# Two extra picked tiles an iteration in the first layer of a graph network, in place of one

### Which function is being tuned?

```python
h = gelu(edge_attr_6 @ kW1 + kb1)           # 6 -> 128, once for all four rounds
h = gelu(h @ kW2 + kb2)                     # 128 -> 128
w = (h @ kW3 + kb3).reshape(-1, 16, 16)
for i in range(4):
    msg = einsum('ei,eio->eo', nodes[src], w)
    agg = segment_sum(msg, dst, n) * inv_deg
    nodes = gelu(agg + nodes @ root_W[i] + root_b[i])
...
msg = einsum('ea,aoi,ei->eo', edge_attr_8, weight_matrix, h1[src])
out = relu(segment_sum(msg, dst, n) + bias)
```

### What does the change do?

Three places change. XF, the number of extra picked tiles an iteration in the first layer, goes from 1 to 2, so an iteration gathers 26 tiles in place of 27. The one-hots of the extra tiles (`compare_extra`) are made at step 1 of the first layer, not at step 3; in the other layers they stay at step 3. The split of the edge attributes into three pieces (`cut_attr6`) goes from step 4 to step 2.

```diff
-XF = 1
+XF = 2
...
                 def picked(layer, it, u):
-                    if u == 3:
+                    if u == (1 if first_layer(layer) else 3):
                         compare_extra(layer * NIT + it)
...
                     spread(0, it, u)
                     bias2(it * U + u + 1, u + 1)
                     half_steps(0, it, u, True)
-                    if u == 4:
+                    if u == 2:
                         dve.wait_ge(s_a6st, (it + 2) * (16 * PIECES))
                         cut_attr6(it + 2)
                     picked(0, it, u)
```

### What does the profiler show before the change?

One profiled execution on the slowest core, in us unless ns is written; L12 is line 12 of the kernel. 1 busy time (PEld: TensorE's weight loads), 2 busy tenths in 40 slices (PEclk: granted clock), 3 DMA queues, 4 the chain that ended last, 5 costly groups with the idle time before them and its releaser, 6 DMA issues.

```text
span 15221.0 us, 501386 instructions
## 1 busy us (share of the span) xinstructions
PE 14679.0 (96%) x173278; PEld 13831.3 (91%) x173278; DVE 9950.3 (65%) x29584; ACT 3675.0 (24%) x11155; POOL 11291.5 (74%) x11947
## 2 busy tenths in 40 slices
PE   7999999999999999999999999999999989999998
PEld 6888888888999999999999999999999988888887
DVE  6555566556666666666666666666666666666666
ACT  3444444442111111111111111111111123333332
POOL 6777777776777777767777776777777767777776
PEclk9999999999999999999999999999999999999999
DMA  4333333334444444444444444444444421111111
GB/s 114 105 103 103 103 105 103 103 105 101 92 91 93 91 93 91 92 94 92 92 92 92 92 92 94 93 91 92 92 92 92 91 65 25 24 24 24 24 25 30
DMA packets 1500390, 1260.61 MB, mean 83 GB/s; under 512 B 656602, under 2 KB 1068369, under 8 KB 1499949
## 3 DMA queue, kind: packets, MB, share of 16 engines
q1 hardware_dynamic: 1117378, 1159.83, 26.5%
q0 software_dynamic: 381856, 98.43, 10.1%
q10 hardware_dynamic: 1072, 1.25, 0.0%
HBM read 979.53 MB, written 278.73 MB: 83 GB/s over the span
## 4 chain that ended last, share of the span: by engine, by line
PE 79%; POOL 9%; issue 7%; DVE 4%; DMA 2%; DVEq 0%; POOLq 0%; ACT 0%; SPq 0%; ACTq 0%
PE pz L1170 22%; PE pm L1084 18%; PE ph L1170 17%; POOL xj L738 9%; PE pz L1183 7%; PE ph L1062 4%; PE phalf L1106 3%; PE phalf L1072 2%; DMA xj<-table,idxh 1%; PE phalf L1103 1%; PE ph L1056 1%; PE phalf L1113 1%; DVE xb L1552 1%; PE phalf L1118 1%; DVE zm L1618 1%
## 5 line engine op out<-in xcount | busy, mean ns | idle before, releaser
L738 POOL DMA_INDIRECT xj<-table,idxh x11919 | 11281.5, 947 | 3900.3 <-issue 3466.6
L1170 PE MATMUL pz<-pieces,pick 128*128 128x224 bf16 x42420 | 4403.5, 259 | 0.0
L1170 PEld LDWEIGHTS pz<-pieces,pick 128*128 128x128 bf16 x42420 | 3992.0, 99 | 167.3 <-issue 108.7
L1084 PE MATMUL pm<-xb,h2e 128*128 128x96 f32 x25856 | 3465.7, 277 | 177.3 <-DVE xb L1552 177.3
L1170 PE MATMUL ph<-pieces,pick 128*128 128x224 bf16 x33936 | 3546.9, 260 | 0.0
L1084 PEld LDWEIGHTS pm<-xb,h2e 128*128 128x128 f32 x25856 | 3152.3, 192 | 260.8 <-DVE xb L1552 238.1
L870 ACT COPY mom<-pm 128x384 f32<-128x384 f32 x3232 | 1546.0, 478 | 7606.0 <-PE pm L1084 7601.1
L1170 PEld LDWEIGHTS ph<-pieces,pick 128*128 128x128 bf16 x33936 | 3230.8, 99 | 86.1 <-issue 18.1
L1552 DVE TENSOR_TENSOR xb<-xj,phot 128x384 f32<-128x384 f32 x4040 | 2203.9, 546 | 654.5 <-DMA xj<-table,idxh 615.9
L1603 DVE TENSOR_SCALAR pick<-code,jbase 128x512 bf16<-128x512 f16 x6377 | 1954.0, 375 | 0.0
L1551 DVE COPY hot<-phot 128x24 f32<-128x24 f32 x3232 | 589.5, 182 | 1475.8 <-DMA xj<-table,idxh 1290.5
(11 more groups left out here) (138 smaller groups left out, 8527.7 us busy)
## 6 DMA issues: line engine op xcount, KB each, us to landing
h2e<-h_d SPq DMA_DIRECT2D x2428, 256.0 KB
h_d<-h2e SPq DMA_DIRECT2D x812, 256.0 KB, 3.5
xj<-table,idxh POOLq DMA_INDIRECT x11919
code<-code_d SPq DMA_DIRECT2D x912, 128.0 KB
a_d<-a6s SPq DMA_DIRECT2D x309, 144.0 KB
at6x<-a_d SPq DMA_DIRECT2D x204, 216.0 KB
codex<-code_d SPq DMA_DIRECT2D x506, 64.0 KB
idxh<-in_src_h SPq DMA_DIRECT2D x1012, 8.0 KB
```

The source lines that it names most:

```text
L738: pool.indirect_dma_start(xj[:, u, k, 0:F], None, table[:, :], bass.IndirectOffsetOnAxis(ap=idxh[:, u // HQ, u % HQ * QT + k:u % HQ * QT + ...
L1084: last = nc.tensor.matmul(pm[u % 2][0:n, t * F * S:(t + 1) * F * S], lhs(t), xb[:, u % 4, t, :, :].rearrange("p i s -> p (i s)"), start=Tr ...
L1170: last = nc.tensor.matmul(pzk[k][t // 2][:, t % 2 * ZW:(t % 2 + 1) * ZW], pick[:, k, j, t * P:(t + 1) * P], pieces[:, j, c, :], start=j == ...
```

### How long did it take before?

| | us |
|---|---|
| time before, median of 3 runs (15220.75 to 15228.42) | 15227.64 |
| the profiled execution | 15223.49 |
| its span | 15221.0 |
| TensorE matmuls busy in the span | 14679.0 (96%) |
| GpSimd busy | 11291.5 (74%) |
| VectorE busy | 9950.3 (65%) |
| ScalarE busy | 3675.0 (24%) |
| first layer, 2,000 us from 1000 to 3000: matmuls busy | 1903.90 |
| the same: weight loads busy | 1698.42 |
| the same: VectorE busy | 1196.28 |
| the same: GpSimd busy | 1495.01 |
| a later layer, 2,500 us from 3700 to 6200: matmuls busy | 2500.00 |

### Did it help?

The kernel now needs 0.87% more time.

The kernel became slower: 15,355.85 us median (15,353.63 to 15,362.04, four runs) against 15,226.91 us for the kernel before beside it. The ratio is 1.0087, with a 95% interval of 1.0074 to 1.0099: +129 us.

A forecast was written before the change was run, and what follows sets the result against it. TensorE was taken to set the first layer's pace, with a short stall on VectorE. Terms of +1.96 and -0.38 us gave +1.58 an iteration, about +150 us over 100 iterations: 15,375 us, range 15,285 to 15,430.

The forecast's parts named there:

- The added matmuls: TensorE, step 6 of the first layer: 21 more matmuls an iteration, dense and on the path, +1.96 us an iteration.
- The earlier split of the edge attributes: At step 4 it delays a bias addition; moved, step 6's spread rows come about 0.4 us earlier: -0.38 us an iteration.
- All iterations of the kernel before taken as alike: First layer: 1,583 gathers in 2,000 us, 27 an iteration, read as 58.6 iterations at 34.1 us each.
- The sum: First layer: +1.96 - 0.38 = +1.58 us an iteration, over 100 iterations about +150 us.
- The gather off the path: GpSimd, first layer: the gather taken away, 1.25 us, is off the path; no wait for gathered rows is listed.
- The moved one-hots: First layer: the moved comparison falls into steps where TensorE has picking to do and VectorE waits; no size given.
- The rival: First layer: gathers set the 34.1 us; one fewer saves up to 1.25 us an iteration, about 15,110 us; faster 0.06.

### Why was the prediction right, and where a term was missing?

The forecast was 15,375 us, slower, and 15,355.85 us were measured. The main cause of the loss is the one it named: 21 more matmuls an iteration on TensorE, whose in-order program sets the first layer's pace. With those 21 left out and all else of the change kept, the kernel took 15,156.21 us, 199.6 less, which is 100 iterations of 2.0 us.

- **The added matmuls**, forecast at +1.96 us an iteration (the row that the forecast names reads 2.00): +2.01, from the weight loads' 2.00 to 4.01 us.
- **The earlier split of the edge attributes**, forecast at -0.38: -0.40. The bias addition behind it now starts 0.05 us after its matmul. The stall of TensorE at step 5 is gone. Most of that at step 6 stays, 1.30 of 1.36 us, because TensorE arrives earlier too.
- **All iterations of the kernel before taken as alike, "34.1 us each": the step that failed.** That was a mean of two kinds of iteration, 33.8 us and, about one in five, 35.4 us, in which the extra matmuls ran near half the granted clock. The change left one of 20 such stretches, which gave back 19 x 1.64 = 31 us that the sum does not have: 161 - 31 = 130. The trace of before held this, but a mean over 2,000 us hides it.
- **The sum.** The two terms' +1.58 us an iteration makes +158 us over 100 iterations and 15,386 us, not "about +150" and 15,375. The rounding, for which no reason was given, happened to bring the number nearer.
- **The gather off the path**: true for this change, after which GpSimd waits 162.0 us in 2,000 for TensorE. But it was a near thing: TensorE's iteration was 33.8 us and 27 gathers take about 33.75. With the split and the one-hots moved and no second tile, an undisturbed iteration of TensorE took 33.4 us, and the gathers, made longer by the moved one-hots, held the mean at 34.6; the kernel took 15,272.85 us, 47 more than before. So on top of the moves the second tile cost 83 us, not 200: what its matmuls cost, 200, less the 117 by which the kernel without them, with one gather fewer, was faster.
- **The moved one-hots**, forecast to fall into idle time: on VectorE they did, as an undisturbed iteration takes 33.39 us with the split moved alone and with both moved. Their cost on GpSimd was not foreseen; in the change as made GpSimd's slack hides it.
- **The rival**, that gathers set the pace before, so that one gather fewer saves time: with the second tile added and nothing moved, the kernel took 15,445.49 us against 15,225.78. Its undisturbed iteration, with one gather fewer, took 35.80 us; less the 2.0 us of the matmuls, that is the 33.8 of before, so TensorE's program alone accounts for it.

What the change missed was in the order. With the 42 extra matmuls issued ahead of the moments of step 6, where TensorE otherwise stands waiting for VectorE, the kernel took 15,219.88 us, 136 less than the change as made, and level with the kernel before. Whether one tile in that order would be faster still was not run.

### What carries over to other kernels?

Work added to the engine that sets the pace is paid in full if it stands behind a stall in that engine's program; issued ahead of the wait, it costs less by what it fills of the stall (here 1.37 us an iteration, 35.40 to 34.03). Look at single iterations before you divide a long window by their number: two kinds of iteration can hide in one mean. And where two engines come out within a tenth of a microsecond of each other, as TensorE and GpSimd here, a saving on one is capped by the other.

### What did the runs show of the hardware?

**The clock.** TensorE fell to 0.5 of its clock for short stretches in iterations with stalls, though it was busy 95% of the layer. With both stalls in place (1.36 us at step 6 and about 0.3 us some four microseconds ahead) the first layer had 20 such stretches from 200 us on, and 29 with the second tile added. With the stall of step 5 gone it had one in the change as made and three with the second tile's matmuls left out; with no stall, none until its last 3 us. Where waits for gathered rows add to the stall, it had 15 with the split moved alone and 36 with the one-hots moved too. That the stalls are what lowers the clock fits these counts; it was not tested apart from them. The Trainium skill, in "TensorE: Matmul & The Clock Gate" (Part 1, What's actually happening), has a gate with two states, 1.2 and 2.4 GHz, and activity as what lifts it; the records here show the same two states, 0.5 and 1.0, and nothing between.

**Gathers under one-hots.** A gather that started 0.42 us ahead of seven one-hot instructions of VectorE took 1.89 us and ended with them; one that started 0.12 us behind them took 0.97. With the one-hots at step 1 and the split moved, 53 gathers of 1,559 took over 1.2 us; with the one-hots at step 3 and all else the same, none of 1,595. In the change as made, where GpSimd waits for TensorE, 15 of 1,467 did. The Trainium skill, in "SBUF — State Buffer" (SBUF: two separate sides), describes a port pair which VectorE, in some modes, and GpSimd hold in turn, and under which GpSimd cannot write the descriptors of its DMAs. The long gathers agree with that. The short ones, which overlap the same instructions, show that an overlap alone is not enough, and the distance does not decide either: of the gathers that began between 0.52 us behind the first one-hot and 0.55 us ahead of it, 53 of 57 were long at step 1 and none of 49 at step 3. What differs between the two steps stays open.
